# First layernorm: the sums of the next rows before the copies of these, two chunks in one copy, rows loaded in halves

**Trace summary.** The page is one execution under the profiler, slowest core; times in us unless marked ns, Lnnn a source line. Parts: engine busy times, 40 slices in busy tenths (PEclk is TensorE's granted clock), DMA queues, the critical chain, the costliest instruction groups (busy, mean ns, idle before and its releaser), DMA issues.

```text
span 4692.3 us, 57562 instructions; the slowest of 8 cores (4681.4 to 4692.3 us)
## 1 busy us (share of the span) xinstructions
PE 4402.3 (94%) x21157; PEld 1995.5 (43%) x21157; DVE 1857.9 (40%) x3527; ACT 575.4 (12%) x1093; POOL 4.2 (0%) x11
## 2 busy tenths in 40 slices
PE   3899999877799999999999999999899999999995
PEld 2444444333344444444444444444344444344442
DVE  5444444655655555555555545455300000111002
ACT  5200000246301001010010100100000000000001
POOL 0000000000000000000000000000000000000000
PEclk7999999988899999999999999999999999999997
DMA  5244444324444444444444444444656555676655
GB/s 181 81 115 115 115 115 120 110 92 151 149 144 138 145 138 139 142 144 138 142 138 145 141 136 142 140 144 138 199 165 169 167 169 153 185 215 182 183 151 174
DMA packets 255181, 685.82 MB, mean 146 GB/s; under 512 B 25398, under 2 KB 33718, under 8 KB 244022
## 3 DMA queue, kind: packets, MB, share of 16 engines
q1 hardware_dynamic: 241484, 641.29, 46.2%
q10 hardware_dynamic: 13424, 40.85, 2.2%
HBM read 625.94 MB, written 56.10 MB: 145 GB/s over the span
## 4 chain that ended last, share of the span: by engine, by line
PE 88%; DMA 4%; DVE 4%; issue 2%; ACT 2%; DVEq 0%; SPq 0%; ACTq 0%
PE bank L505 25%; PE bank L557 24%; PE bank L298 14%; PE bank L479 6%; PE bank L490 6%; PE bank L484 6%; DMA hring<-dn_s 3%; PE bank L448 2%; PE bank L318 1%; DVE st L621 1%; PE bank L382 1%; PE bank L512 1%; PE bank L274 1%; DVE xh L763 0%; ACT tm L1033 0%
## 5 line engine op out<-in xcount | busy, mean ns | idle before, releaser
L505 PE MATMUL bank<-xln,usb 128*128 128x512 bf16 x5504 | 1202.0, 379 | 1.3 <-DVE usb L867 1.3
L505 PEld LDWEIGHTS bank<-xln,usb 128*128 128x128 bf16 x5504 | 538.5, 98 | 650.9 <-issue 1.8
L557 PE MATMUL bank<-hid1g,hring 128*128 128x512 bf16 x2752 | 609.8, 380 | 18.6 <-DMA hring<-dn_s 18.6
L557 PE MATMUL bank<-hid0g,hring 128*128 128x512 bf16 x2752 | 609.5, 381 | 11.6 <-DMA hring<-dn_s 11.6
L935 DVE COPY ffn<-bank 128x512 bf16<-128x512 bf16 x64 | 27.2, 425 | 1122.7 <-PE bank L577 1122.7
L557 PEld LDWEIGHTS bank<-hid1g,hring 128*128 128x128 bf16 x2752 | 266.9, 98 | 341.5 <-issue 30.0
L557 PEld LDWEIGHTS bank<-hid0g,hring 128*128 128x128 bf16 x2752 | 267.8, 98 | 333.4 <-issue 20.3
L298 PE MATMUL bank<-vt,raw 128*128 128x512 bf16 x1536 | 364.1, 380 | 2.2 <-ACT vt L967 2.2
L298 PE MATMUL bank<-vt,gsum 128*128 128x512 bf16 x1536 | 363.3, 379 | 0.0
L865 DVE TENSOR_TENSOR usb<-rawb 128x512 bf16<-128x512 bf16 x344 | 145.5, 423 | 463.5 <-DMA rawb<-gu_s 279.9
L479 PE MATMUL bank<-sx,rawa 128*128 128x512 bf16 x1376 | 326.0, 380 | 1.0 <-DVE sx L778 1.0
(11 more groups left out here) (129 smaller groups left out, 2752.7 us busy)
## 6 DMA issues: line engine op xcount, KB each, us to landing
hring<-dn_s SPq DMA_DIRECT2D x640, 256.0 KB, 2.7
rawb<-gu_s SPq DMA_DIRECT2D x258, 512.0 KB, 3.6
rawa<-gu_s SPq DMA_DIRECT2D x172, 512.0 KB, 5.0
raw<-conv_s SPq DMA_DIRECT2D x192, 384.0 KB, 3.2
rawb<-gu_s SPq DMA_DIRECT2D x86, 544.0 KB, 4.6
hid_d<-hstage ACTq DMA_DIRECT2D x43, 512.0 KB, 2.8
xw<-xs SPq DMA_DIRECT2D x9, 2048.0 KB, 8.7
xh<-xs SPq DMA_DIRECT2D x16, 1024.0 KB, 6.5
```

The lines of the kernel that those rows point to most:

```text
L505: m = pe.matmul(bank[:, :], u2(n, quad)[:, k * 128:(k + 1) * 128], rhs[:, 4 * i + k, :], start=(i == 0 and k == 0), stop=False)
L557: i = pe.matmul(B[dc % 2][:, :], w[:, ti * 128:(ti + 1) * 128], hch(t, k), start=(k == 0), stop=False)
```

**Starting point.**

| what | before |
|---|---|
| time, median of 3 runs | 4691.61 us |
| lowest and highest run | 4691.23 and 4716.52 us |
| the profiled execution, its own time | 4693.84 us |
| its span in the trace (slowest core) | 4692.3 us |
| TensorE busy | 4402.3 us (94%) |
| VectorE busy | 1857.9 us (40%) |
| ScalarE busy | 575.4 us (12%) |
| share of TensorE in the chain that ended last | 88% |
| L298, matmuls of the convolution, share of that chain | 14% |
| L274, matmuls of the first transform, share of that chain | 1% |
| L621, `bn_stats` of the first layernorm, share of that chain | 1% |
| load of one window `xw`, median from issue to landing | 8.7 us |

**Computes.**

```python
def _layernorm(x, axis=-1, eps=1e-5):
    m = jnp.mean(x, axis=axis, keepdims=True)
    v = jnp.var(x, axis=axis, keepdims=True)
    return (x - m) / jnp.sqrt(v + eps)
...
        x = lax.conv_general_dilated(inputs, conv_w, window_strides=(1,), padding='SAME', dimension_numbers=('NWC', 'WIO', 'NWC')) + conv_b
...
    x = x + _layernorm(_L0_attn_ref(_layernorm(x, axis=-1), ...), axis=-1)
    x = x + _layernorm(_L0_ffn_ref(_layernorm(x, axis=-1), ...), axis=-1)
```

**Patch.** ScalarE now copies the first 11 banks of a window and VectorE the last 5, and one copy takes the two chunks of a bank. VectorE takes the sums and scale of window w+1 and then copies window w; ScalarE normalises window w and then copies the same window w. The rows of a window are loaded as two halves of 2048 columns with a semaphore each, and the sums begin on the first half. The first four convolution weight loads stand behind the loads of windows 4 to 7, before 0 to 3. The wait for the constants moves behind this stage on VectorE and ScalarE; TensorE keeps its own.

```diff
--- before.py
+++ after.py
@@ -34,10 +34,8 @@
 XROWS = 8 * 2 * WP + 128
 
 
-A_ACT = (0, 2, 4, 5, 6)
-A_DVE = (1, 3, 7)
-A_ACT_K = [k for k in range(16) if k % 8 in A_ACT]
-A_DVE_K = [k for k in range(16) if k % 8 in A_DVE]
+A_ACT_K = list(range(11))
+A_DVE_K = list(range(11, 16))
 
 CJ = 8
 RAW_SLOTS = 4
@@ -221,7 +219,7 @@
     S = {n: es.enter_context(nc.semaphore("sem_" + n)) for n in names}
     CS = es.enter_context(nc.semaphore("sem_const"))
     LS = es.enter_context(nc.semaphore("sem_lora"))
-    XW = [es.enter_context(nc.semaphore(f"sem_xw{i}")) for i in range(2)]
+    XW = [[es.enter_context(nc.semaphore(f"sem_xw{i}{h}")) for h in range(2)] for i in range(2)]
     RS = [es.enter_context(nc.semaphore(f"sem_raw{i}")) for i in range(RAW_SLOTS)]
     VS = es.enter_context(nc.semaphore("sem_wv"))
     PBS = es.enter_context(nc.semaphore("sem_pb"))
@@ -265,10 +263,10 @@
                 bank = B[k % 8]
                 if w > 0 or k >= 8:
                     kp, wp = (k - 8, w) if k >= 8 else (k + 8, w - 1)
-                    if k % 8 in A_ACT:
-                        pe.wait_ge(S["a_ea"], wp * 10 + A_ACT_K.index(kp) + 1)
+                    if kp in A_ACT_K:
+                        pe.wait_ge(S["a_ea"], wp * len(A_ACT_K) + A_ACT_K.index(kp) + 1)
                     else:
-                        pe.wait_ge(S["a_ed"], wp * 6 + A_DVE_K.index(kp) + 1)
+                        pe.wait_ge(S["a_ed"], wp * len(A_DVE_K) + A_DVE_K.index(kp) + 1)
                 for q in range(2):
                     dc = 2 * k + q
                     i = pe.matmul(bank[:, q * 4 * WP:q * 4 * WP + 4 * n],
@@ -278,8 +276,8 @@
                 i.then_inc(S["a_mm"], 1)
 
     def pe_conv(pe):
-        pe.wait_ge(S["a_ea"], NW * 10)
-        pe.wait_ge(S["a_ed"], NW * 6)
+        pe.wait_ge(S["a_ea"], NW * len(A_ACT_K))
+        pe.wait_ge(S["a_ed"], NW * len(A_DVE_K))
         for cc in range(CC3):
             bank = B[4 * (cc % 2):4 * (cc % 2) + 4]
             for j in range(CJ):
@@ -604,26 +602,35 @@
         ve.tensor_scalar(s[:, 53:54], s[:, 48:49], s[:, 52:53], -1.0,
                          op0=ALU.mult, op1=ALU.mult).then_inc(S[p + "_nm"], 1)
 
+
+    def transform_pair(w, k):
+        p0, n = pairs_of(w)
+        dst = vt[:, :, 2 * k:2 * k + 2, p0:p0 + n].rearrange("p i q t -> p q i t")
+        src = B[k % 8][:, 0:8 * WP].rearrange("p (q r) -> p q r", q=2)[:, :, 0:4 * n].rearrange(
+            "p q (i t) -> p q i t", i=4)
+        return dst, src
+
     def v_transform_out(ve, w):
-        p0, n = pairs_of(w)
         for k in A_DVE_K:
             ve.wait_ge(S["a_mm"], w * 16 + k + 1)
-            for q in range(2):
-                i = ve.tensor_copy(vt[:, :, 2 * k + q, p0:p0 + n],
-                                   B[k % 8][:, q * 4 * WP:q * 4 * WP + 4 * n].rearrange("p (i t) -> p i t", i=4))
-            i.then_inc(S["a_ed"], 1)
+            dst, src = transform_pair(w, k)
+            ve.tensor_copy(dst, src).then_inc(S["a_ed"], 1)
+
+    def v_window_stats(ve, w):
+        s = st[w % 2]
+        for k in range(8):
+            if k % 4 == 0:
+                ve.wait_ge(XW[w % 2][k // 4], 16 * (w // 2 + 1))
+            ve.bn_stats(s[:, k * 6:(k + 1) * 6], xw[w % 2][:, k * 512:(k + 1) * 512]).then_inc(S["a_bn"], 1)
+        v_stats_end(ve, "a", w, s)
+        v_scale(ve, "a", w, s)
 
     def v_input(ve):
+        v_window_stats(ve, 0)
         for w in range(NW):
-            s = st[w % 2]
-            ve.wait_ge(XW[w % 2], 16 * (w // 2 + 1))
-            for k in range(8):
-                ve.bn_stats(s[:, k * 6:(k + 1) * 6], xw[w % 2][:, k * 512:(k + 1) * 512]).then_inc(S["a_bn"], 1)
-            v_stats_end(ve, "a", w, s)
-            v_scale(ve, "a", w, s)
-            if w > 0:
-                v_transform_out(ve, w - 1)
-        v_transform_out(ve, NW - 1)
+            if w + 1 < NW:
+                v_window_stats(ve, w + 1)
+            v_transform_out(ve, w)
 
     def v_sums(ve, n):
         w3 = raw[n % RAW_SLOTS].rearrange("p (g e) -> p g e", g=3)
@@ -941,8 +948,8 @@
         v_last_scales(ve, t)
 
     def vector_prog(ve):
+        v_input(ve)
         ve.wait_ge(CS, 32)
-        v_input(ve)
         v_conv(ve)
         v_heads(ve)
         v_attention(ve)
@@ -959,15 +966,6 @@
         sc.wait_ge(S[p + "_va"], n + 1)
         sc.activation(s[:, 51:52], s[:, 50:51], AF.Sqrt).then_inc(S[p + "_sd"], 1)
 
-    def s_transform_out(sc, w):
-        p0, n = pairs_of(w)
-        for k in A_ACT_K:
-            sc.wait_ge(S["a_mm"], w * 16 + k + 1)
-            for q in range(2):
-                i = sc.copy(vt[:, :, 2 * k + q, p0:p0 + n],
-                            B[k % 8][:, q * 4 * WP:q * 4 * WP + 4 * n].rearrange("p (i t) -> p i t", i=4))
-            i.then_inc(S["a_ea"], 1)
-
     def s_input(sc):
         for w in range(NW):
             s = st[w % 2]
@@ -977,9 +975,10 @@
             sc.wait_ge(S["a_nm"], w + 1)
             sc.activation(xb[w % 2][:, :], xw[w % 2][:, :], AF.Identity, bias=s[:, 53:54],
                           scale=s[:, 52:53]).then_inc(S["a_ap"], 1)
-            if w > 0:
-                s_transform_out(sc, w - 1)
-        s_transform_out(sc, NW - 1)
+            for k in A_ACT_K:
+                sc.wait_ge(S["a_mm"], w * 16 + k + 1)
+                dst, src = transform_pair(w, k)
+                sc.copy(dst, src).then_inc(S["a_ea"], 1)
 
     def s_conv(sc):
         for cc in range(CC3):
@@ -1132,8 +1131,8 @@
         sc.dma_start(band[:, :], band_in).then_inc(CS, 16)
         sc.dma_start(lora[:, :], lcon).then_inc(LS, 16)
         sc.preload_act_table(AF.Sqrt)
+        s_input(sc)
         sc.wait_ge(CS, 32)
-        s_input(sc)
         s_conv(sc)
         sc.preload_act_table(AF.Exp)
         s_attention(sc)
@@ -1208,9 +1207,11 @@
         for w in range(NW):
             if w >= 2:
                 sy.wait_ge(S["a_ap"], w - 1)
-            sy.dma_start(xw[w % 2][:, :], xs[w * 2 * WP:w * 2 * WP + 128, :]).then_inc(XW[w % 2], 16)
-            if w < RAW_SLOTS:
-                y_raw(sy, w)
+            for h in range(2):
+                sy.dma_start(xw[w % 2][:, h * 2048:(h + 1) * 2048],
+                             xs[w * 2 * WP:w * 2 * WP + 128, h * 2048:(h + 1) * 2048]).then_inc(XW[w % 2][h], 16)
+            if 4 <= w < 4 + RAW_SLOTS:
+                y_raw(sy, w - 4)
         for n in range(RAW_SLOTS, N_CONV + 4):
             y_raw(sy, n)
         sy.wait_ge(S["conv"], N_CONV)
```

**Estimate beforehand.** Until the convolution, VectorE and ScalarE taking turns were the limit, not TensorE. Eight turns saving 32 us, plus 1 to 3 at the start, less 3 for losses, gave about 31 us saved: 4661 us, range 4653 to 4673.

**Effect.** Change in run time: -0.73%.

The changed kernel takes 4665.15 us (median of 15 runs, the lowest 4656.38), the kernel before 4699.88 us on the same chips (median of 15, the lowest 4691.23). The ratio is 0.9927, with a 95% interval of 0.9909 to 0.9945: 0.55% to 0.91% faster, some 34 us.

What follows compares the result with a forecast made beforehand.

Steps and rivals of the forecast that it cites:

- The main cause: Window loop before the convolution: sums put ahead of the copies run while ScalarE copies, cutting 14.90 us to 10.9.
- The ring of before: One old turn, 14.90 us: normalising 3.80, 20 copies 5.11, then sums 5.67, then 0.88 to the next normalising.
- The ring of after: One new turn, in series on ScalarE: scale 0.88, normalising 3.80, first-pair wait 0.7, copies 5.5; together 10.9 us.
- the double copy: ScalarE's copy of two chunks at once: about 0.50 us each, 11 per window, 5.5 us.
- the wait for the first pair: After normalising: 0.14 us until TensorE starts, 2 x 0.20 of matmuls, about 0.15 to the copy; 0.7 in all.
- TensorE keeps ahead: In the window loop TensorE makes a chunk pair in 0.40 us, ahead of the copies.
- VectorE needed: VectorE's work per new turn: sums 5.7, scale 0.9, five double copies at 0.5 to 0.6; about 9.5 us, fitting.
- Eight turns: Over the nine windows, eight turns save 8 x 4.0 = 32 us if nothing is lost.
- slower copies and losses between them: Deduction of 3 us from the saving, for slower double copies and semaphore gaps between them.
- The start: First sums, which waited until 13.71: half loads and conv weights moved behind bring 1 to 3 us.
- The way to the other side: Double copies cost over 1 us each, loads arrive late: turn beyond 15.5 us, kernel 4697 us; no separate chance given.

**Why the prediction was right.**

The prediction was 4661 us (4653 to 4673) from 4691.6, a ratio of 0.9935; measured were 4665.15 us and 0.9927 (0.9909 to 0.9945). Direction, main cause and size were right. It summed 31 us up to the start of the convolution, where the traces show 35.8; several terms were off, some of them against each other, so that the closeness of the total is in part luck.

**The main cause.** Before, VectorE's sums of the next window were a link of a ring of waits around VectorE, ScalarE and TensorE that repeated every 14.90 us. With the sums ahead of the copies they run beside ScalarE's work. The new order alone, with single copies and the old loads, brought the step to 11.12 us, shortened the way from the first normalising to the convolution from 126.7 to 100.6 us, and took 4671.6 and 4671.8 us in two runs where the kernel before took 4695.4 in the median. Two more sums per window lengthened the step of the kernel before by 0.98 us and that of the changed kernel by 0.00.

**The ring of before.** The prediction put one turn as normalising 3.80, ScalarE's 20 copies 5.11, sums 5.67 and 0.88 for the scale. These add up to 15.46, more than the 14.90 they should explain. The chain of waits of the kernel before shows the real ring (core 0; start us, us, what):

```profile
73.69 3.25 issue
76.94 0.59 ACT vt L967 x2
...
77.66 3.21 PE bank L274 x16
...
81.28 0.38 DVE vt L612
81.66 4.76 DVE st L621 x8
...
87.25 0.21 ACT st L960
```

The first row is most of ScalarE's normalising, which starts at 73.23. From start to start the links are normalising 3.71, two copies 0.72, 16 matmuls 3.62, VectorE's copy 0.38, the sums with their end 5.59, and the scale from the square root on 0.88: together 14.90. Only the first two of ScalarE's 20 copies are in it. They free a bank, TensorE then makes the second half of the old window (16 matmuls), VectorE copies its last bank and only then starts the sums. That is why double copies alone, which shortened ScalarE's copies by 0.64 us a window, moved the step by 0.13 us and the timed kernel not measurably (1.0014, 0.9979 to 1.0049). That all 20 copies came before the sums was wrong; that the sums came last and in series was right, and on that the forecast rested.

**The ring of after.** Predicted was 0.88 + 3.80 + 0.7 + 5.5 = 10.9 us; measured 10.42. The chain of the changed kernel (core 2):

```profile
37.14 3.81 ACT xb L976
...
41.19 3.59 PE bank L272 x18
...
44.84 0.36 ACT vt L981
...
45.27 0.31 ACT vt L981
...
45.70 0.04 ACT vt L981
...
46.13 0.66 ACT vt L981
46.79 0.10 ACT st L967
```

The mis-sized term is the double copy, taken at 0.50 us. In the trace the eleven start one every 0.43 us, from 41.82 to 46.13, and the square root follows at 46.56. So the step is normalising 3.80, the wait for the first pair 0.88 (predicted 0.7), eleven copies 4.74 (predicted 5.5), and 1.00 from the start of the square root to the next normalising (predicted 0.88). The chain names TensorE for the first copies, but TensorE makes a pair in 0.40 (3.59 for 18 matmuls), faster than the copies come, and the timeline shows no idle time of ScalarE between them. With the double copies put into the kernel before, ScalarE also starts one every 0.43, the first five from banks that had long been full. So 0.43 is ScalarE's own pace, and the claim that TensorE keeps ahead held. VectorE needed 8.66 of the 10.42 us (1.76 idle), where the prediction had about 9.5.

**What a double copy saves.** Single copies start every 0.24 us, in the kernel before and in the new order, double ones every 0.43, so one merge saves 0.05 us. In the new order 11 merges save 0.55 us a window (22 copies in 5.29, 11 in 4.74), and the way from the start of the square root behind them to the next normalising falls by another 0.15 (1.15 to 1.00). There it counts in full, since the step fell from 11.12 to 10.42 (the two kernels differ in their loads too, but in neither does a wait for a load stand in the steady step). In the old order ten merges on ScalarE and six on VectorE were worth 0.13 us a step. The Trainium skill, page "ScalarE: Activation LUTs", under "Step-by-step: what each stage is for", gives 0.833 ns for an element. By it 228 elements are 0.190 us and 456 are 0.380, an estimate from that page; the measured paces both lie 0.05 above these, so the trace agrees with a time per element plus a small fixed cost that a merge saves.

**Eight turns.** The prediction multiplied eight turns by 4.0 us and took off 3 us for slower copies and losses between them that did not come. On core 0 there are seven full steps, which save 31.3 us: 28.42 to 132.82 before, 26.51 to 99.62 after. The very first step grew, from 8.14 us (20.28 to 28.42) to 10.32 (16.19 to 26.51), because before it ended without copies and now it has all copies of the first window in it. The end, from the last normalising to the convolution, fell from 14.17 to 11.57. The first normalising starts 4.1 us earlier. So 4.1 + 31.3 - 2.2 + 2.6 = 35.8 us, where the prediction had 31.

**The start.** 1 to 3 us were expected from halves, later weight loads and the moved waits for the constants. The first normalising starts 4.1 us earlier (20.28 to 16.19), but the longer first step leaves 1.9 of them (28.42 to 26.51). The load changes alone, put into the kernel before, started the convolution 2.9 us earlier, left the step at 14.9, and moved the timed kernel by nothing that can be told from noise (0.9996, 0.9972 to 1.0020).

**The way to the other side** was that double copies cost over 1 us and loads come late. ScalarE's double copies came every 0.43 us, and in the steady windows of the changed kernel no wait for `xw` stands before the sums.

**Not separated.** The order and the split of 11 and 5 banks always went together, and so did the new order of VectorE and that of ScalarE, which now copies the window it has just normalised. With the old split ScalarE would wait, in its copies of a window, for banks that VectorE would free only after its own wait for ScalarE's next square root, and that comes after these copies: neither would go on. So the new order needs a split in which ScalarE has the first banks. This is argued from the program and was not tried. Halves, weight order and constant waits were not tried one by one either.

**What to carry to other kernels.**

When two engines take turns over a loop of windows, follow the ring of waits once around and check that its links add up to the step; then look for the link that needs nothing from this turn, here the sums of the next window, and move it ahead of the work that waits. Shortening work beside the ring brought next to nothing until the order was right: the merged copies were worth 0.13 us a step before the reordering and 0.70 after it. A cheap proof of what is on the ring is to add a little of it: 0.98 us of extra sums lengthened the step of the kernel before by 0.98 and that of the changed kernel by nothing.

**What was not expected of the hardware.**

In the changed kernel's profiled execution cores 2 and 3 took 4686.5 and 4680.5 us, cores 0 and 1 4654.9 and 4658.1, though all four start the convolution within 1.0 us of each other. Busy time in stretches of core 2 (us, PE busy (x) PEld busy (x) DVE, ACT and POOL busy (x), then the granted clock, DMA share and GB/s):

```profile
1220.00:1240.00 20.00, 20.00 (x80) 8.10 (x79) 9.28 (x19) 1.22 (x2) 0.00 (x0) 0.81 0.33 84
1240.00:1260.00 20.00, 20.00 (x78) 8.27 (x76) 7.68 (x15) 2.40 (x4) 0.00 (x0) 0.81 0.34 103
...
1320.00:1340.00 20.00, 20.00 (x96) 8.94 (x95) 10.70 (x21) 1.17 (x2) 0.00 (x0) 1.00 0.54 158
```

And core 0 at the same time:

```profile
1220.00:1240.00 20.00, 19.89 (x94) 8.89 (x95) 9.08 (x19) 3.63 (x6) 0.00 (x0) 1.00 0.51 156
```

From 1220 to 1300 core 2 was granted 0.81 in every stretch of 20 us, a value between 1.2 GHz (0.5) and 2.4 GHz (1.0), while TensorE was busy all the time, and did 78 to 80 matmuls in 20 us, where core 0 did 93 to 95; in the stretch from 1320 it was back at 1.0 with 96. Core 3 shows the same values. Cores 6 and 7 of the same execution (4673.4 and 4673.5 us) had a stretch at 0.81 earlier, from 960 to 1010 on core 6. The kernel before with the double copies alone showed 0.81 on cores 6 and 7 again, from 1240 to 1340 on core 6 (4705.1 and 4707.8 us against 4682.3 to 4687.6 on the rest). So it does not belong to this change, but it is about as large as the gain, and one execution of each kernel could have hidden the result. The Trainium skill, page "TensorE: Matmul & The Clock Gate", Part 1, tells of a limit on peak current that sets a whole die to 13/16 (0.81) for as long as the load lasts. The level agrees; that it held two cores of four, and ended under a load that went on, does not, and in the profiled execution of the kernel before the clock of all eight cores is only ever 0.5 or 1.0. What sets it off was not tested.
